# Adding the output bias of two expert layers in the weighing on VectorE, and splitting layer 3's first weights on GpSimd

## The diff under test

The bias product of layers 1 and 2 and all that prepares it are removed: the loading, rounding and splitting of `b2`, the splitting and turning of the routing weights, the product on TensorE and the addition on VectorE. Instead the biases are loaded as 16 more rows of `b1_in`, turned with it, and copied to `b2T`, in which one column holds one expert's bias. The weighing becomes one `scalar_tensor_tensor` for each expert, (Y + bias) x weight. For layer 3's first weights GpSimd makes the high part (before: ScalarE) and the low part (before: VectorE).

```diff
-        bias_loads = [(b2_raw(l, part // 2)[at(32 * b + part * E, E), :], a[f"L{l + 1}_ffn_b2"])
-                      for l in range(2) for b in range(P // 32) for part in range(3)]
-        bias_loads += [(l3_b2[at(32 * b, E3), :], a["L3_ffn_b2"]) for b in range(P // 32)]
+        bias_loads = [(l3_b2[at(32 * b, E3), :], a["L3_ffn_b2"]) for b in range(P // 32)]
...
+            (b1_in[at(2 * E * Q, E), :], a["L1_ffn_b2"]),
+            (b1_in[at(2 * E * Q + E, E), :], a["L2_ffn_b2"]),
...
# GpSimd
-            for step in range(B2_STEP, B2_STEP + 8):
-                pool.wait_ge(gru_h, step)
-                b2_part((step - B2_STEP) // 4, (step - B2_STEP) % 4)
...
+            for e in range(E3):
+                pool.wait_ge(w1_turned, e + 1)
+                own(nc.gpsimd.tensor_copy(l3_up[0][:, e, :], l3_up_turned[:, e, :]))
+                nc.gpsimd.tensor_tensor(out=l3_up[1][:, e, :], in0=l3_up_turned[:, e, :], in1=l3_up[0][:, e, :],
+                                        op=ALU.subtract).then_inc(w1_split, 1)
...
# ScalarE
+                    nc.scalar.activation(b2T[:, :], m[:, at(2 * E * Q, 2 * E)], ACT.Copy)
...
-                if n in W1_SLOTS:
-                    e = W1_SLOTS.index(n)
-                    sc.wait_ge(w1_turned, e + 1)
-                    nc.scalar.activation(l3_up[0][:, e, :], l3_up_turned[:, e, :], ACT.Copy).then_inc(w1_hi, 1)
...
# VectorE
-                if n - 2 in W1_SLOTS:
-                    e = W1_SLOTS.index(n - 2)
-                    dve.wait_ge(w1_hi, e + 1)
-                    tt(l3_up[1][:, e, :], l3_up_turned[:, e, :], l3_up[0][:, e, :], ALU.subtract).then_inc(w1_split, 1)
...
-                cols = slice(0, SET_EXPERTS[i] * N)
...
-                by_expert = [t[:, cols].rearrange("p (e i t) -> p e i t", i=TILES, t=P) for t in (product, Y[j % 2])]
-                tt(by_expert[0], by_expert[1], mix_of(l, k, first, SET_EXPERTS[i]), ALU.mult).then_inc(y_free, 1)
+                for e in range(SET_EXPERTS[i]):
+                    by_tile = [t[:, at(e * N, N)].rearrange("p (i t) -> p i t", i=TILES) for t in (product, Y[j % 2])]
+                    last = stt(by_tile[0], by_tile[1], b2T[:, at(l * E + first + e, 1)],
+                               mix_of(l, k, first + e, 1)[:, 0, :, :], ALU.add, ALU.mult)
+                last.then_inc(y_free, 1)
...
-            def add_bias(n):
-
-                for l, stream in enumerate("AB"):
-                    if unit(n - BIAS_LAG)[:2] == (stream, 0):
-                        k = unit(n - BIAS_LAG)[2]
-                        x = chunk_of(x1, k)
-                        tt(x, x, taken(f"sum{l}", k)[:, 0:N], ALU.add).then_inc(m_free, 1)
-                        dve.wait_ge(m_free, m_of(f"sum{l}", k) + 1)
...
-                        if back == 5:
-                            split_weights(l, k)
-                            turn_weights(mix_parts[:, :, :].bitcast(F32), comb_turned, (combT_a, combT_b)[l]).then_inc(combT_ready, 1)
...
# TensorE
-                tmm(m[:, 0:2 * E * Q], b1_in[:, :], ident[0:2 * E * Q, 0:2 * E * Q])
+                tmm(m[:, 0:2 * E * Q + 2 * E], b1_in[:, :], ident[0:2 * E * Q + 2 * E, 0:2 * E * Q + 2 * E])
...
-                        tmm(m[:, 0:N], b2[l][:, :].bitcast(F32), (combT_a, combT_b)[l][:, :].bitcast(F32)).then_inc(m_full, 1)
...
+                if c == 0:
+                    pe.wait_ge(ld_bias, 16 * len(bias_loads))
```

More of the change, by code:

```diff
@@ L70 @@
 SET_EXPERTS = {i + 2 * experts - 1: experts for i, experts in SETS.items()}
-BIAS_LAG = 7
 def unit(n):
@@ L115 @@
 W2_LATE = 6
-B2_STEP = 12
 L3_WIDE = 8
@@ L129, in x_mid @@
     names = [(name, unit(n - lag)[2]) for name, lag, place in (
-        ("c", 4, ("C", 5)), ("f", 4, ("F", 5)), ("logits", 5, ("C", 5)), ("sum0", BIAS_LAG, ("A", 0)),
-        ("sum1", BIAS_LAG, ("B", 0))) if unit(n - lag)[:2] == place]
+        ("c", 4, ("C", 5)), ("f", 4, ("F", 5)), ("logits", 5, ("C", 5))) if unit(n - lag)[:2] == place]
     return names
@@ L219, in adaln_ffn_program @@
         rnn_b = sb("rnn_b", [D, 1])
-        b2 = [sb(f"l{l}_b2", [P, D], F32R) for l in (1, 2)]
+        b2T = sb("b2T", [P, 2 * E])
         gate_w = sb("gate_w", [P, 2, E])
@@ L309, in adaln_ffn_program @@
             cond_pair = sb("cond_pair", [40, D], scope=early)
-            b1_in = sb("b1_in", [2 * E * Q, P], scope=early)
+            b1_in = sb("b1_in", [2 * E * Q + 2 * E, P], scope=early)
             relu = sb("relu", [P, 2, 512], scope=early)
@@ L348, in adaln_ffn_program @@
         mix, mix_turned = sb("mix", [P, 32]), sb("mix_turned", [P, 32])
-        comb_turned = sb("comb_turned", [P, TILES, 32])
         group_mask = sb("group_mask", [P, P // 32])
@@ L357, in adaln_ffn_program @@
         R12 = [score, sig_a, sig_b, rank, mask, gap, top, den]
-        combT_a = sb("combT_a", [P, N], F32R)
-        combT_b = sb("combT_b", [P, N], F32R)
-        mix_parts = sb("mix_parts", [P, TILES, 32], F32R)
         pair_w = sb("pair_w", [P, 4 * D], F32R)
@@ L425, in adaln_ffn_program @@
         l1_split, z_scaled, pre_full, l2_gelu = sem("l1_split"), sem("z_scaled"), sem("pre_full"), sem("l2_gelu")
-        pair_ready, gru_scaled, b2_ready = sem("pair_ready"), sem("gru_scaled"), sem("b2_ready")
-        w1_turned, w1_hi, w1_split, w2_hi = sem("w1_turned"), sem("w1_hi"), sem("w1_split"), sem("w2_hi")
+        pair_ready, gru_scaled = sem("pair_ready"), sem("gru_scaled")
+        w1_turned, w1_split, w2_hi = sem("w1_turned"), sem("w1_split"), sem("w2_hi")
         w2_turned, w2_split = sem("w2_turned"), sem("w2_split")
@@ L434, in adaln_ffn_program @@
         soft_gap, soft_tanh, comb_ready = sem("soft_gap"), sem("soft_tanh"), sem("comb_ready")
-        combT_ready = sem("combT_ready")
         dw_stored, dw_loaded, weighted_full = sem("dw_stored"), sem("dw_loaded"), sem("weighted_full")
@@ L467, in adaln_ffn_program @@
             (b1_in[0:E * Q, :], a["L1_ffn_b1"].rearrange("e (q p) -> (e q) p", p=P)),
-            (b1_in[E * Q:, :], a["L2_ffn_b1"].rearrange("e (q p) -> (e q) p", p=P)),
+            (b1_in[at(E * Q, E * Q), :], a["L2_ffn_b1"].rearrange("e (q p) -> (e q) p", p=P)),
+            (b1_in[at(2 * E * Q, E), :], a["L1_ffn_b2"]),
+            (b1_in[at(2 * E * Q + E, E), :], a["L2_ffn_b2"]),
             (l3_p_in[:, :], a["L3_ffn_P_w"]),
@@ L484, in adaln_ffn_program @@
         ]
-        def b2_raw(l, part, parts=1):
-            return l3_up_turned[:, l, part * D:(part + parts) * D]
-        bias_loads = [(b2_raw(l, part // 2)[at(32 * b + part * E, E), :], a[f"L{l + 1}_ffn_b2"])
-                      for l in range(2) for b in range(P // 32) for part in range(3)]
-        bias_loads += [(l3_b2[at(32 * b, E3), :], a["L3_ffn_b2"]) for b in range(P // 32)]
+        bias_loads = [(l3_b2[at(32 * b, E3), :], a["L3_ffn_b2"]) for b in range(P // 32)]
         FIRST, SMALL, LATE = len(first_loads), len(small_loads) + len(address_loads), len(late_loads)
@@ L518, in _ @@
                 sp.dma_start(dst, src).then_inc(ld_small, 16)
-            sp.wait_ge(zeros, 5)
+            sp.wait_ge(zeros, 2)
             for dst, src in late_loads:
@@ L622, in _ @@
                                base=0, pattern=[[-1, P]], channel_multiplier=1).then_inc(ident_made, 1)
-            for t in (cond_pair[:, :], b2_raw(0, 0, 2), b2_raw(1, 0, 2), l3_b2[:, :]):
+            for t in (cond_pair[:, :], l3_b2[:, :]):
                 pool.memset(t, 0.0).then_inc(zeros, 1)
-            pool.memset(mix_parts[:, :, :].bitcast(F32), 0.0).then_inc(zeros, 1)
             own(pool.memset(rank_mask[:, :], 1.0 / (D * R)))
@@ L671, in _ @@
             pool.wait_ge(m_free, m_of("mid", 1) + 1)
-            pool.wait_ge(zeros, 6)
+            pool.wait_ge(zeros, 3)
             own(nc.gpsimd.tensor_tensor(out=pair_bias[:, 3 * D:], in0=pair_bias[:, 3 * D:], in1=cond_pair[:, :], op=ALU.add))
@@ L1214, in turn_w1 @@
                     e = W1_SLOTS.index(n)
-                    if e == 0:
-                        dve.wait_ge(b2_ready, 2)
                     dve.wait_ge(ld_w1[e], 16 * W1_LOADS)
@@ L1324, in layer_sums @@
                     v.tensor_copy(l2_x[:, :], l2_in[:, :]).then_inc(m_free, 1)
[L1326 to L1334, removed]
             def turn_weights(weights, turned, on_groups):
@@ L1353, in routing @@
                 for l, stream in enumerate("AB"):
-                    for back in (0, 1, 2, 3, 4, 5):
+                    for back in (0, 1, 2, 3, 4):
                         if unit(n - back)[:2] != (stream, 0):
@@ L1500, in _ @@
                 add_layer(n, ADDS)
-                add_bias(n)
                 turn_w1(n)
@@ L1924, in _ @@
                 sums_l0(n)
-                layer_bias(n)
                 l2_pre(n)
```

## The program it belongs to

```python
# layer 1 (layer 2 is alike, with its own weights and normalisation)
weights, indices = jax.lax.top_k(gates, TOP_K)
weights = jax.nn.softmax(weights, axis=-1)
h = jax.nn.gelu(jnp.einsum('bsd,edf->bsef', x, W1) + b1, approximate=False)
all_out = jnp.einsum('bsef,efd->bsed', h, W2) + b2
expert_out = jnp.take_along_axis(all_out, indices[..., None], axis=2)
out = jnp.sum(expert_out * weights[..., None], axis=2)
# layer 3
y = jnp.zeros((x.shape[0], W.shape[1]), x.dtype)
for e in range(W.shape[0]):
    y = y + x @ W[e].T * dw[:, e:e + 1]
```

## Baseline

| what | value |
|---|---|
| median of 3 runs | 571.64 us (571.62 to 571.8) |
| the profiled execution | 570.99 us |
| its span | 569.2 us |
| PE busy | 548.2 us (96%), 11090 instructions |
| VectorE (DVE) busy | 342.0 us (60%), 1178 instructions |
| ScalarE (ACT) busy | 270.1 us (47%), 939 instructions |
| GpSimd (POOL) busy | 55.6 us (10%), 79 instructions |
| chain that ended last | PE 74%, DVE 13%, DMA 4%, ACT 4%, issue 3% |
| granted TensorE clock | 9 (tenths, 9 is 90% or more) in all 40 slices |

### Profiler output for the unedited kernel

How to read it: one execution, slowest core, us unless ns; L and a number is a source line. 1 busy time by engine, 2 the same in 40 slices (tenths; PEclk the granted TensorE clock), 3 DMA queues, 4 the chain that set the end, 5 groups by cost and what they waited for, 6 DMA issues and landing times.

```text
span 569.2 us, 25245 instructions
## 1 busy us (share of the span) xinstructions
PE 548.2 (96%) x11090; PEld 410.3 (72%) x11090; DVE 342.0 (60%) x1178; ACT 270.1 (47%) x939; POOL 55.6 (10%) x79
## 2 busy tenths in 40 slices
PE   8989899999999999999999999999899999999997
PEld 8877666676677666665666666666698898898996
DVE  2784656865454556565665672696894754756414
ACT  2354565555655456564665666667523323311110
POOL 4220011000000000000000000000402402313310
PEclk9999999999999999999999999999999999999999
DMA  9498000002003223032230204325002003012000
GB/s 251 84 307 283 4 5 5 5 5 78 3 5 97 42 78 59 4 96 41 79 59 4 78 5 151 91 63 180 10 12 102 8 4 112 8 26 95 6 1 9
DMA packets 56070, 36.33 MB, mean 64 GB/s; under 512 B 30696, under 2 KB 49688, under 8 KB 55448
## 3 DMA queue, kind: packets, MB, share of 16 engines
q1 hardware_dynamic: 53552, 33.94, 21.1%
q10 hardware_dynamic: 2408, 0.78, 0.7%
HBM read 34.06 MB, written 0.64 MB: 61 GB/s over the span
## 4 chain that ended last, share of the span: by engine, by line
PE 74%; DVE 13%; DMA 4%; ACT 4%; issue 3%; SPq 1%; POOL 1%; DVEq 0%; POOLq 0%
PE U L1566 30%; PE Y L1566 30%; PE HH L1566 6%; PE ZR L1566 4%; PE M L1566 3%; DVE acc_a L955 2%; DMA l_bc<-dw 2%; DMA l_bc<-dmix 1%; DVE rh L955 1%; DMA dmix<-mix_turned 1%; DVE x L947 1%; DVE cmp_a L947 1%; SPq L546 1%; ACT cand_keep L774 1%; DVE cmp_b L947 1%
## 5 line engine op out<-in xcount | busy, mean ns | idle before, releaser
L1566 PE MATMUL U<-l_x,l_up 128*32 128x256 f32 x2048 | 136.9, 380 | 1.6 <-ACT gated L796 1.6
L796 ACT ACTIVATE gated<-U,b1T 128x256 f32<-128x256 f32 x256 | 106.5, 472 | 0.0
L1566 PEld LDWEIGHTS U<-l_x,l_up 128*32 128x32 f32 x2048 | 60.9, 111 | 20.4 <-ACT gated L796 2.1
L778 ACT ACTIVATE h<-ZR,rnn_b 128x8 f32<-128x8 f32 x128 | 34.2, 267 | 75.7 <-PE ZR L1566 75.7
L1566 PE MATMUL Y<-gated,l_dn 128*32 128x256 f32 x1024 | 68.6, 380 | 0.5 <-DVE product L947 0.5
L1041 DVE TENSOR_TENSOR_SCAN h_gru<-blend,cand_keep 128x32 f32<-128x32 f32 x128 | 28.7, 224 | 62.1 <-ACT cand_keep L774 60.7
L774 ACT ACTIVATE cand_keep<-HH 128x16 f32<-128x16 f32 x128 | 23.9, 187 | 88.4 <-PE HH L1566 88.2
L1566 PEld LDWEIGHTS HH<-rh,gru_u 128*32 128x32 f32 x1024 | 26.5, 108 | 47.3 <-DVE rh L955 41.2
L1566 PE MATMUL U<-scaled_hi,l_up_hi 128*128 128x256 f32 x192 | 57.3, 299 | 0.0
L1566 PE MATMUL U<-scaled_hi,l_up_lo 128*128 128x256 f32 x192 | 54.3, 283 | 0.0
L1566 PE MATMUL U<-scaled_lo,l_up_hi 128*128 128x256 f32 x192 | 54.1, 282 | 0.0
(11 more groups left out here) (275 smaller groups left out, 1083.7 us busy)
## 6 DMA issues: line engine op xcount, KB each, us to landing
l_bc<-dw SPq DMA_DIRECT2D x4, 1536.0 KB, 7.1
stage<-L_ffn_W_dram SPq DMA_DIRECT2D x48, 64.0 KB, 2.3
w_raw<-L_ffn_W_dram SPq DMA_DIRECT2D x12, 256.0 KB, 3.2
l_bc<-dmix SPq DMA_DIRECT2D x9, 256.0 KB, 3.9
l_bc<-dmix SPq DMA_DIRECT2D x3, 768.0 KB, 7.0
l_up<-L_ffn_W_dram SPq DMA_DIRECT2D x1, 2048.0 KB, 9.1
l_up<-L_ffn_w_dram SPq DMA_DIRECT2D x1, 2048.0 KB, 13.9
l_weighted<-dmix SPq DMA_DIRECT2D x3, 512.0 KB, 5.6
```

The lines of the kernel that those rows point to most:

```text
L778: nc.scalar.activation(h3[:, at((step + 1) * B, B)], ZR[:, at(step % CT * B, B)], ACT.Tanh, bias=rnn_b[:, 0:1]).then_inc(rnn_h, 1)
L796: last = nc.scalar.activation(gated[:, n % 4, h * N:(h + 1) * N], U[n % 2][:, h * N:(h + 1) * N], ACT.Gelu, bias=b1T[:, col:col + 1])
L1566: return nc.tensor.matmul(out, lhsT, rhs, start=start, stop=stop, skip_group_check=shared)
```

## Measured

New time over old: 1.0031, so close to no change.

The kernel after takes 573.54 us, median of 20 runs, against 571.31 us for 20 runs of the kernel before beside them: ratio 1.0031, 95% interval 1.0016 to 1.0046. Two of the 20 runs of after, 662.81 and 1050.82 us, lie far above the other 18 (570.6 to 576.97) and are left out of the ratio. It is slower by about 2 us; 567.2 us was forecast. The profiled execution of after took 571.91 us, its span is 570.2 us.

What follows compares the result with a forecast made beforehand. TensorE's stream of products was taken to bound layers 1 and 2: 571.6 us less 3.5 for bias products and 0.9 for less waiting for rh gave 567.2 us, between 565.6 and 569.4, with 0.91 for faster.

Steps and rivals of the forecast that it cites:

- What leaves TensorE's stream therefore leaves the time: Layers 1 and 2: TensorE's products set the pace; its longest class of waits, for rh, is only 2.8 us.
- 8 x 0.44 = 3.5 us.: TensorE, layers 1 and 2: eight bias products removed (two layers, four chunks), each costing 0.44 us of the stream.
- About 1 us less of waiting for rh: Recurrence: VectorE loses weight splitting, bias addition and twelve 692 ns subtractions, so TensorE waits about 1 us less.
- The strongest other side: GpSimd slows VectorE on the same tiles: 24 weighings make rh late, 9.1 us come back, 577 us; slower given 0.04.
- Two of about 420 ns: VectorE's weighing of two experts, 683 ns, becomes two instructions: about 0.16 us more in each of 24 weighings.
- No new wait for Y: TensorE's wait for a weighing to free a Y bank, 0.5 us before, was expected to get no new addition.
- the first weights of layer 3 finished long before they are read: Layer 3's first weights, now made by GpSimd, would be ready long before they are read; no time charged.

Runs made afterwards that it cites:

- The two parts alone: After, layer 3's first weights split by ScalarE and VectorE as before: 573.03 us, 1.0033. Before, GpSimd making both parts of them, bias products kept: 572.32 us, 1.0014.

## Review

### Why the prediction was wrong

The kernel after took 573.54 us, 1.0031 (1.0016 to 1.0046) times the kernel before, where 567.2 us was forecast. **The main cause: TensorE's stream got 0.44 us shorter in each of eight places, but VectorE then came later for the recurrence by more than that.** Between 118 and 345 us, where six of the eight products lay, TensorE's waits, nearly all for VectorE, rose from 3.1 to 8.6 us, against 2.6 us of products gone.

VectorE was late for two reasons. GpSimd's subtractions hold its instructions: four of the six recurrence steps that lost a product took 2.71 to 2.76 us (2.35 before), with a scan of 1.06 to 1.08 us in each and not 0.22. And the routing weights, which pass through HBM, are not there when the weighing comes sooner: the other two steps took 1.91 us, but the next step, behind a weighing that stood for its weights, took 2.43 and 3.17 us (1.92 before).

That the place of the weighing costs time is shown by the bias change alone: 573.03 us, 1.0033 (1.0009 to 1.0058), and with each chunk's first weighing one slot later 570.88 us, 0.9982 (0.9958 to 1.0005). That GpSimd's subtraction can cost time is shown by the bias change with only the subtraction given to GpSimd: 578.83 us, 1.0131 (1.0093 to 1.017). Inside the kernel after it is less sharp: with the subtractions back on VectorE it took 570.57 us, 1.0005 (0.9981 to 1.0029), which overlaps the interval of after, and in that trace VectorE waited 5.0 us for weights where no scan was held any more.

1. *"What leaves TensorE's stream therefore leaves the time"*. This step failed. From the small waits of before it took it that TensorE alone sets the pace. In fact the weighing ran just behind its weights: between 118 and 345 us of before each chunk's first weighing began 0.02 to 0.44 us after its weights had landed, and VectorE stood for them 0.3 us at most. The 0.44 us of the bias product lay between the making of the weights and their use. The weights took 6.8 to 7.7 us there from their making, through a store to HBM and a broadcast back, to their landing, and this path got no shorter (6.9 to 9.0 us with the bias change alone). Without the product VectorE stood up to 2.30 us for them (at that place the broadcast took 5.3 us, 3.6 in before), rh of the recurrence stood behind the weighing in its queue, and TensorE stood for rh. With the bias change alone and a product of the same length put back in every place, the kernel took 574.04 us (1.0044, 1.0022 to 1.0065) against 573.03: 3.5 us of TensorE's work cost about 1 us, and the two intervals leave no room for 3.5. But the time of before did not come back with it, so the missing product is not the whole reason that the weights were late.

2. *"8 x 0.44 = 3.5 us."* The size was right for the stream. A recurrence step with such a product took 2.35 us, and 1.91 us without, where nothing else held it. In a kernel with GpSimd making only the high parts, the first weighing one slot later and the loads sent 10 slots ahead, the bias change moved the ratio from 1.0021 (1.0007 to 1.0035) to 0.9965 (0.995 to 0.998): about 3.2 us. With the later weighing alone it moved it from 1.0013 (1.0001 to 1.0025) to 0.9982 (0.9958 to 1.0005), about 1.8 us; so the whole 3.5 us was not shown in every case.

3. *"About 1 us less of waiting for rh"*, since VectorE's queue would lose work. This failed. VectorE's busy time fell by 0.5 us only (342.0 to 341.5): the subtractions that left it were replaced by the longer weighing and by instructions that GpSimd held up. A scan of the recurrence usually takes 0.22 us; in six places of after it took 1.06 to 1.08 us and ended together with GpSimd's subtraction, and TensorE waited 3.4 us for it, a wait that before does not have. The copy l_x took 1.26 and 1.27 us in two places, where 0.28 is usual, and TensorE waited 0.8 us for it once. The Trainium skill, "SBUF — State Buffer", section "Who interferes with whom", says that a VectorE instruction with two SBUF inputs, or in a two-port mode, shares a path with a GpSimd instruction that reads SBUF, that the first to issue keeps it until its end, and that outside those modes an instruction with at most one SBUF input is not touched. The traces agree: the scan, with two SBUF inputs, went from 0.22 to 1.06 us, and the weighing, which reads one input from PSUM, took 0.85 us beside a GpSimd subtraction of 1.29 us, as long as alone.

4. *The strongest other side, GpSimd slowing VectorE, 577 us.* The direction was right; it was put in the wrong place and given too small a chance. It was charged to the weighings, which GpSimd does not hold, by a multiplication of layer 3 that takes 902 ns in before and 904 in after. What it holds are the recurrence's small instructions, by the rest of its own 1.28 us. How much that costs hangs on where they meet: with ScalarE making the high part, GpSimd's subtraction met rh, which lasted 1.21 us and not 0.17, and the kernel took 578.83 us (1.0131, 1.0093 to 1.017).

5. *"Two of about 420 ns"* for the weighing of two experts. A miss in size: 475 ns each, a pair 0.85 to 0.88 us where 0.84 was forecast and 0.67 to 0.69 was before. Moved one slot, with the same length, it cost nothing that could be measured. Whether its 0.2 us has a share where the first weighing runs just behind its weights, no run separates.

6. *"No new wait for Y"*, and the first weights of layer 3 finished long before they are read. The second held: the last split ends at 332.9 us and the first product of layer 3 that reads one starts at 410.0. In the last chunk the wait for a Y bank rose from 0.5 to 1.7 us, where before had 1.6 us of another wait.

The two parts alone cost 1.9 and 0.8 us (the second not told apart from nothing), together 2.2, which is not told apart from their sum. At three of the six first weighings of after, 118 to 345 us, GpSimd's hold-up falls just ahead and so passes part of the time in which the weights come.

What stays open: what keeps TensorE's instructions from being issued (below); why the first scan of the recurrence ended at 54.5 us in one execution and at 56.2 in another; what sets the length of a broadcast (3.1 to 5.5 us in these traces), and with it the rest of the lateness that the removed product does not explain; why, with the broadcasts of five of eight chunks sent early, the bias change still gained nothing (1.0021, 0.9996 to 1.0046, against 1.0011, 0.9988 to 1.0035), though TensorE's waits for the issue of instructions grew there; and how the measured 2 us divide between the two reasons inside the kernel after, since its version with the late weighing (572.62 us, 1.0024, 1.0003 to 1.0045) and that without GpSimd's subtraction (1.0005) have intervals that overlap.

### What to carry to other kernels

Before counting work that leaves the busiest engine as time, look at what comes next in the slots it leaves: a consumer that waits little or not at all may be running just behind a DMA, and then the removed work was cover; move the consumer with it. Work given to GpSimd is not free for VectorE: see which of VectorE's instructions it will run beside, and keep it away from short ones with two SBUF inputs that stand on a recurrence. Here GpSimd's subtraction held the recurrence; its cast, which took a copy of 0.64 us from ScalarE, did no harm that could be measured (before with the cast alone: 1.0007, 0.9988 to 1.0026), and no gain by itself is shown. With the cast, a later weighing and later loads the kernel took 569.26 us, 0.9965 (0.995 to 0.998) of before.

### What the runs showed of the hardware

- *A short stop of TensorE can cost more than itself.* After a stop of 2.10 us the granted clock was 0.58 and then 0.50 (1.2 GHz) for some 3.5 us, and one step of the recurrence took 3.54 us, not 1.92. It does not go by the length of the stop alone: before with GpSimd's cast had the same behind a stop of 1.38 us, and the bias change with the early broadcasts had a stop of 1.93 us without it.
- *TensorE can run out of instructions.* Its waits that the profile calls issue were 0.2 to 1.9 us each, in most of the kernels, in the middle of groups of equal products. Each of 39 such waits (20 traces, 60 to 430 us) ended 1.2 to 1.8 us after a 16 KB packet of the instruction queue, and many stand in or behind bursts of loads; one such burst, with the bias change and the late weighing, looks so (queue, packets, MB, share of the 16 DMA engines, 250 to 256 us), and TensorE stood from 253.66 to 254.34:

```profile
q1 hardware_dynamic: 4077, 1.30, 91.4%
q8 instruction: 1, 0.02, 1.0%
```

The Trainium skill, "Advanced Engine Details and Errata", section "ISA Cache", gives cache lines of 16 KB, 256 instructions; the traces agree: the packets have 16 KB, and in after that queue carried 86 of them while TensorE executed 2 x 11026 products and weight loads, 256 for each packet. That the loads delay the packets is argued from where the gaps stand; no run here shows it by itself, and moving the loads moved the gaps without removing them.
- *GpSimd holds VectorE for the rest of its instruction, and only some instructions.* The scan, rh and the copy l_x were held by the subtraction, 0.22 us becoming 1.06, 0.17 becoming 1.21 and 0.28 becoming 1.27; cand_keep was held by the cast, 0.17 becoming 0.58 to 0.63. Weighings from PSUM were not held.
